# Edge filter of a fused transformer kernel: grey values kept for all images, halo rows in one product per filter

## The edit

Each of the eight images gets grey values of its own: six of them lie in the second halves of `ks` and `qs`, which no stack fills until image 1's, and two in `prob`. The two cross matrices per tap are gone; instead the crossing rows of an image are copied in three column shifts into six partitions by two small transfers, and one product with a six-row matrix (`corner`) per filter adds them. The pixel loads of all images are issued ahead of the stores and stacks of image 0. Images 2 to 5 are filtered before the ring, images 6 and 7 in it. The second set of kind rows is written after the edges of image 5.

```diff
     h, mv, rstd, bn, ident, eps = G["h"], G["mv"], G["rstd"], G["bn"], G["ident"], G["eps"]
-    OFFS = (-1, 0, 1, 1 - P, P - 1)
+    OFFS = (-1, 0, 1)
     scratch = nc.dram_tensor("parts_dram", [3, 3, C, T], BF16, kind="Internal").ap()
...
     FIRST = -(-NR // EARLY)
-    TAPS = [(f, kx) for f in range(2) for kx in range(3)]
+    TAPS = [(f, kx) for f in range(2) for kx in range(4)]
+    BESIDE = 6
...
         j, n = divmod(r - len(PREPARE), len(TAPS))
-        return (j + 3, n) if 0 <= j < B - 4 else (None, None)
+        return (j + BESIDE, n) if 0 <= j < B - BESIDE else (None, None)
...
         pix = in_prob(2, 3, 2, IMG).rearrange("p (u c a n) -> p u c a n", u=2, c=3, a=2)
-        gray = in_prob(2, 2, IMG + 2).rearrange("p (u a n) -> p u a n", u=2, a=2)
         mag = in_prob(2, 2, 2, IMG).rearrange("p (u f a n) -> p u f a n", u=2, f=2, a=2)
-        band = in_prob(2, 3, 3, P).rearrange("p (f k o n) -> p f k o n", f=2, k=3, o=3)
+        band = in_prob(2, 3, P).rearrange("p (f k n) -> p f k n", f=2, k=3)
+        corner = in_prob(2, P)[0:6].rearrange("p (f n) -> p f n", f=2)
         masks = in_prob(len(OFFS), P).rearrange("p (o n) -> p o n", o=len(OFFS))
+        k1 = ks[:, 1].rearrange("p k h t -> p (k h t)").bitcast(F32)
+        q1 = qs[:, 1].rearrange("p h t -> p (h t)").bitcast(F32)
+        GW, SW = 2 * (IMG + 2), 2 * IMG
+        grays = [(k1[:, 0:BESIDE * GW], 0), (in_prob(B - BESIDE, GW), BESIDE)]
+        side_rows = [(q1[0:6, 0:BESIDE * SW], 0), (in_prob(B - BESIDE, SW)[0:6], BESIDE)]
+        def place(areas, i, width):
+            area, first = areas[i >= BESIDE]
+            return area[:, (i - first) * width:(i - first + 1) * width].rearrange("p (a n) -> p a n", a=2)
+        def gray_of(i):
+            return place(grays, i, GW)
+        def side_of(i):
+            return place(side_rows, i, SW)
         wn = [w.rearrange("p (a c) -> p a c", a=KC) for w in
...
         wTd, wTe = sig("w0_turned"), sig("w0_copied")
-        al_done, vp_ready, ks_ready, vz = sig("al_done"), sig("vp_ready"), sig("ks_ready"), sig("vz")
+        al_done, vp_ready, ks_ready, vz = sig("al_done"), sig("vp_ready"), [sig(f"ks_ready{b}") for b in range(2)], sig("vz")
         taps_in, text_in, kinds_made, mx_zero = sig("taps_in"), sig("text_in"), sig("kinds_made"), sig("mx_zero")
         pix_in = [sig(f"pix_in{u}", 48) for u in range(2)]
+        side_in = [sig(f"side_in{i}") for i in range(B)]
+        side_zero, corner_in = sig("side_zero"), sig("corner_in")
         masks_done, ident_done, bands_done, borders = sig("masks_done"), sig("ident_done"), sig("bands_done"), sig("borders")
...
                 image(0)
+                sp.wait_ge(side_zero.sem, 2)
+                sp.dma_start(corner[0:3, :, P - 1], scharr[:, 0, 2, :].rearrange("f b -> b f"), allow_slow_non_contiguous=True).then_inc(corner_in.sem, 16)
+                sp.dma_start(corner[3:6, :, 0], scharr[:, 0, 0, :].rearrange("f b -> b f"), allow_slow_non_contiguous=True).then_inc(corner_in.sem, 16)
                 for n, w in enumerate((wq, wk, wkp, wv, wo)):
...
                              .rearrange("p a b -> p (a b)")).then_inc(alpha_in.sem, 16)
-                sp.wait_ge(kinds_made.sem, 4)
-                for b in range(2):
+                def kinds(b):
                     for kp in range(KINDS):
                         sp.dma_start(ks[NS:NS + 4, b, kp], kind_rows[:, kp].unsqueeze(1).to_broadcast([4, H0, T])
-                                     ).then_inc(ks_ready.sem, 16)
-                for i in range(2, 5):
+                                     ).then_inc(ks_ready[b].sem, 16)
+                for i in range(2, B):
                     image(i)
+                sp.wait_ge(kinds_made.sem, 4)
+                kinds(0)
                 store_parts(0)
-                for half in range(2):
-                    stacks(0, 0, half)
-                image(5)
-                image(6)
+                stacks(0, 0, 0)
+                stacks(0, 0, 1)
+                sp.wait_ge(edges_done.sem, edges_done.at(BESIDE, 0))
+                kinds(1)
                 for m in range(3):
                 stacks(1, 1, 0)
-                image(7)
                 for half in range(2):
...
                                    channel_multiplier=1).then_inc(ident_done.sem, 1)
+                pool.wait_ge(bands_done.sem, 18)
                 for kp in range(KINDS):
...
                     u, (f, kx) = i % 2, TAPS[n]
+                    gray, side = gray_of(i), side_of(i)
                     if n == 0:
                             pe.wait_ge(mag_done.sem, mag_done.at(i - 1, 0))
+                    if i == 0 and kx == 0:
+                        pe.wait_ge(bands_done.sem, 9 * (f + 1))
                     out = ps[:, 4 + 2 * u + f].rearrange("p (a c) -> p a c", a=2)
-                    g = gray[:, u, :, kx:kx + IMG]
-                    pe.matmul(out, band[:, f, kx, 0], g, start=(kx == 0), stop=False)
-                    pe.matmul(out[:, 0], band[:, f, kx, 1], g[:, 1], start=False, stop=False)
-                    mm = pe.matmul(out[:, 1], band[:, f, kx, 2], g[:, 0], start=False, stop=(kx == 2))
+                    if kx < 3:
+                        mm = pe.matmul(out, band[:, f, kx], gray[:, :, kx:kx + IMG], start=(kx == 0), stop=False)
+                    else:
+                        if f == 0:
+                            pe.wait_ge(side_in[i].sem, 32)
+                        mm = pe.matmul(out, corner[:, f], side, start=False, stop=True)
                     if n == len(TAPS) - 1:
...
-                pe.wait_ge(bands_done.sem, 30)
+                pe.wait_ge(corner_in.sem, 32)
                 for n in range(len(TAPS)):
...
                     freed.append((signal, n + 1))
-                for n in range(len(TAPS)):
-                    edges(2, n)
+                for i in range(2, BESIDE):
+                    for n in range(len(TAPS)):
+                        edges(i, n)
                 pe.wait_ge(rest_done.sem, rest_done.at(0, 3 * KC))
...
                         edges(i, n)
-                for n in range(len(TAPS)):
-                    edges(B - 1, n)
-                pe.wait_ge(ks_ready.sem, 64)
+                for b in range(2):
+                    pe.wait_ge(ks_ready[b].sem, 32)
                 pe.wait_ge(vp_ready.sem, 1)
...
+                def sides(i):
+                    gray, side = gray_of(i), side_of(i)
+                    act.wait_ge(gray_step.sem, gray_step.at(i, 3))
+                    act.wait_ge(side_zero.sem, 2 if i < 2 else 4)
+                    for a, row in ((1, gray[0:1, 1, 0:IMG]), (0, gray[P - 1:P, 0, 0:IMG])):
+                        shifted = bass.AP(row.tensor, row.offset, [list(row.ap[0]), [1, 3], [1, IMG]])
+                        act.dma_start(side[3 * (1 - a):3 * (2 - a), 1 - a], shifted).then_inc(side_in[i].sem, 16)
+                act.wait_ge(borders.sem, 3)
+                sides(0)
+                sides(1)
                 magnitudes(0)
                     act.copy(wT[:, n].rearrange("p k c -> p (k c)"), ps[:, n % 4]).then_inc(wTe.sem, 1)
-                act.wait_ge(borders.sem, 5)
                 roots(0, 1)
+                sides(2)
                 magnitudes(1)
...
                     high_part(0, n, (KC + n) % 4)
+                    if n < 5:
+                        sides(n + 2)
                 for n in range(2):
                     copy_v(0, 0, n, (4 * KC + n) % 4)
-                magnitudes(2)
+                sides(7)
+                for i in range(2, BESIDE):
+                    magnitudes(i)
                 for r in range(FIRST):
...
                         magnitudes(i)
-                magnitudes(B - 1)
-                roots(2, B)
+                    if edges_before(r, 4) == B - 1:
+                        roots(2, B)
                 act.wait_ge(h_edge.sem, h_edge.at(B, 0))
...
                     u = i % 2
-                    g = gray[:, u, :, 1:IMG + 1]
+                    g = gray_of(i)[:, :, 1:IMG + 1]
                     dve.wait_ge(pix_in[u].sem, pix_in[u].at(i // 2, 48))
-                    if i >= 2:
-                        dve.wait_ge(edges_done.sem, edges_done.at(i - 1, 0))
                     dve.tensor_scalar(g, pix[:, u, 0], GRAY[0], None, ALU.mult).then_inc(gray_step.sem, 1)
...
                 dve.memset(eps[:], EPS).then_inc(borders.sem, 1)
-                for u in range(2):
-                    for c in (0, IMG + 1):
-                        dve.memset(gray[:, u, :, c:c + 1], 0.0).then_inc(borders.sem, 1)
+                dve.memset(corner, 0.0).then_inc(side_zero.sem, 1)
+                dve.memset(side_rows[0][0][:, 0:2 * SW], 0.0).then_inc(side_zero.sem, 1)
+                for area, _ in grays:
+                    dve.memset(area.rearrange("p (n w) -> p n w", w=IMG + 2)[:, :, 0:IMG + 2:IMG + 1], 0.0
+                               ).then_inc(borders.sem, 1)
                 dve.memset(mx[:], 0.0).then_inc(mx_zero.sem, 1)
...
```

(35 more changed lines are left out.)

## The program it belongs to

```python
gray = jnp.einsum('bchw,c->bhw', x, w)[:, None]          # x: (8, 3, 256, 256)
edges = jax.lax.conv_general_dilated(gray, scharr, window_strides=(1, 1), padding='SAME', ...)
edge = jnp.sqrt(jnp.square(edges)).sum(axis=1) / 2
h = jnp.concatenate([edge, txt], axis=1)                 # (8, 384, 256)
h = h + attention(layernorm(h), W_Q, W_K, W_V, W_K_prime, W_O, alpha)
...
```

## Baseline

| | us |
|---|---|
| median of 3 runs | 1941.53 (1939.67 to 1943.0) |
| profiled execution | 1939.7 |
| its span | 1937.9 |
| TensorE busy in the span | 1780.5 (92%) |
| VectorE busy | 1008.1 (52%) |
| ScalarE busy | 674.1 (35%) |

### One profiled run, no edit

One profiled execution on the slowest core, in us unless ns is written; L12 is line 12 of the kernel. 1 busy time (PEld: TensorE's weight loads), 2 busy tenths in 40 slices (PEclk: granted clock), 3 DMA queues, 4 the chain that ended last, 5 costly groups with the idle time before them and its releaser, 6 DMA issues. The chain is left out here.

```text
span 1937.9 us, 29556 instructions
## 1 busy us (share of the span) xinstructions
PE 1780.5 (92%) x10095; PEld 1156.9 (60%) x10095; DVE 1008.1 (52%) x2080; ACT 674.1 (35%) x1287; POOL 409.3 (21%) x417
## 2 busy tenths in 40 slices
PE   6798999989999996899957999998999999999997
PEld 4454344444444433577743566666667667999997
DVE  4586778768777875788845544452321111222221
ACT  2104656556565674455522322332211110111110
POOL 1300210211201000798821221111032120101010
PEclk9899999999999997999988999999999999999999
DMA  5943436435444212000029100000010002242211
GB/s 135 167 66 38 75 63 87 75 40 96 73 57 78 36 58 86 1 0 0 0 69 342 35 0 0 0 1 1 1 41 25 24 33 93 102 164 101 98 35 32
DMA packets 112564, 117.53 MB, mean 61 GB/s; under 512 B 11470, under 2 KB 104400, under 8 KB 112209
## 3 DMA queue, kind: packets, MB, share of 16 engines
q1 hardware_dynamic: 99312, 87.93, 22.0%
q10 hardware_dynamic: 9504, 18.88, 2.7%
q0 software_dynamic: 3648, 9.46, 1.3%
HBM read 80.87 MB, written 35.29 MB: 60 GB/s over the span
## 5 line engine op out<-in xcount | busy, mean ns | idle before, releaser
L795 DVE TENSOR_REDUCE mx<-ps_a 128x1 f32<-128x384 f32 x768 | 384.5, 551 | 87.0 <-PE ps_a L501 84.9
L699 ACT ACTIVATE prob<-ps_a 128x768 f32<-128x768 f32 (+1 forms) x512 | 306.2, 650 | 116.6 <-PE ps_a L514 116.5
L501 PE MATMUL ps_a<-ks,qs 96*128 96x384 bf16 x768 | 214.6, 334 | 19.4 <-DMA ks<-parts_dram 9.9
L514 PE MATMUL ps_a<-qs,ks 100*128 100x384 bf16 x768 | 207.6, 330 | 10.3 <-issue 5.1
L1966 PEld LDWEIGHTS ps_e<-xTr,w 128*128 128x128 f32 x1792 | 206.0, 193 | 2.2 <-issue 0.8
L1966 PE MATMUL ps_e<-xTr,w 128*128 128x128 f32 x1792 | 206.3, 276 | 0.6 <-DVE xTr L2139 0.6
L1902 PE MATMUL ps_e<-xT_all,w 128*128 (+1 forms) x512 | 169.8, 491 | 0.9 <-ACT xT_all L1993 0.9
L501 PEld LDWEIGHTS ps_a<-ks,qs 96*128 96x128 bf16 x768 | 61.5, 98 | 172.8 <-DVE mx L795 101.6
L525 PE MATMUL ps_a<-prob,vp 128*32 128x384 f32 x1536 | 163.3, 498 | 0.0
L1902 PEld LDWEIGHTS ps_e<-xT_all,w 128*128 128x128 f32 x512 | 97.5, 192 | 66.5 <-issue 1.8
L2029 ACT ACTIVATE gel_r<-ps_e 128x512 f32<-128x512 f32 x56 | 33.4, 597 | 281.1 <-PE ps_e L1966 281.1
(11 more groups left out here) (241 smaller groups left out, 2642.5 us busy)
## 6 DMA issues: line engine op xcount, KB each, us to landing
ks<-parts_dram SPq DMA_DIRECT2D x192, 96.0 KB, 6.7
w<-in_L_ffn_W_dram ACTq DMA_DIRECT2D x18, 1024.0 KB, 7.6
parts_dram<-parts SPq DMA_DIRECT2D x24, 576.0 KB, 3.7
qs<-parts_dram SPq DMA_DIRECT2D x96, 96.0 KB, 4.2
prob<-in_x_dram SPq DMA_DIRECT2D x24, 256.0 KB, 5.8
w<-in_L_ffn_W_dram SPq DMA_DIRECT2D x6, 1024.0 KB, 12.1
grouped_x<-empty_row SPq DMA_DIRECT2D x1, 4352.0 KB, 24.2
grouped_h<-empty_row SPq DMA_DIRECT2D x1, 4240.5 KB, 35.0
```

Source lines behind the costliest of these rows:

```text
L501: mm = pe.matmul(ps[:, r % 3, 0:T], qs[0:NS, b, u // 2, t * P:(t + 1) * P], ks[0:NS, b, u % 2, u // 2], start=True, stop=True)
L514: mm = pe.matmul(ps[:, 4 + t, 0:T], ks[0:NS + 4, b, kp, hh, t * P:(t + 1) * P], qs[0:NS + 4, b, hh], start=True, stop=True)
L699: act.activation(prob[:, g % 2, j, ts.start:ts.stop], ps[:, 4 + ts.start:4 + ts.stop, 0:T], ACT.Exp).then_inc(exp_done.sem, 1)
L795: dve.tensor_reduce(at, ps[:, r % 3, 0:T], AX.X, ALU.max).then_inc(ring_free.sem, 1)
```

## Measured

| | before | after |
|---|---|---|
| median of 4 runs, us | 1941.78 (1939.67 to 1943.0) | 1912.67 (1909.91 to 1913.98) |
| span of the profiled execution, us | 1937.9 | 1908.1 |
| first ring products, us from the start | 73.96 | 73.57 |
| first tap between ring products | 94.38 | 94.02 |
| second row of maxima done (start of its last step) | 153.46 | 136.00 |

The account below looks back on a forecast made before the run. TensorE was taken to set the pace between ring products (2.21 us against VectorE's 1.49). Gains of 2 + 17 + 2 + 12 = 33 us, less 2 for small copies, gave 31 us less: 1910 us, range 1900 to 1924.

Parts of the forecast that it names:

- The ring: Score-product steps after the first ones: 24 taps at 2.21 us become 16 pieces and 8 bare steps, 17 us less.
- Behind the ring: Between the second row of maxima and the turn's first inputs: the last image's remaining work goes, 12 us less.
- Up to the ring: Opening stage before the first ring products: the ring begins at about 72 us, 2 us earlier.
- Image 0's low parts: Ahead of the ring: the last of them come about 8 us earlier, no longer waiting behind image 1's edges and bands.
- The first steps of the ring: Start of the ring: the grey values of image 4 leave these steps, 2 us less.
- The allowance of 2 us for the small copies: Deduction from the gain for sixteen side-row copies and their waits, seen by TensorE once per image: 2 us.
- the front part: Stretch through the ring's first steps: ring begins 2 us earlier, and its first steps take 2 us less.
- What follows the stage: Everything after the opening stage: claimed to be the same work, only started earlier, with no gain of its own.

## Review

### Why the prediction was right

The kernel became 29.1 us faster (ratio 0.9849, interval 0.9832 to 0.9866), where 31 us were forecast. The main cause is that TensorE's filter work left the places where it set the pace. With the short product and the new order four images instead of one are filtered ahead of the ring of score products (30.5 us), and the ring begins no later than before. The room is TensorE's wait of 9.87 us for transfers, the 10.3 us of the one image that stood there, and 10.5 us by which image 0 is through earlier. The ring is then paced by VectorE and nothing but VectorE's last small steps stands behind it. Neither part does this by itself. With the new order but the old cross products the kernel was 8.0 us faster than before; with the short product but the old order, 0.8 us, in a run that lost some 5 us to a late copy of image 0's side rows. Even with these it would stay far below the 29.1 us that both give together.

- **The ring, 17 us forecast.** A tap between two groups of ring products made the step 2.21 us, and I expected about 1.55 us with the narrower product and 1.45 us without one. Measured were 17.1 us (59.1 to 42.0), and VectorE's idle time ahead of the maxima fell from 11.1 to 1.4 us. With the old products in the new order the same stretch took 47.4 us, with the new product in the old order 58.8 us. So fewer images in the ring make most of it (11.7 us). By VectorE's account the 17.1 us are 9.7 us of waiting, 5.5 us of grey values made elsewhere and 2.0 us of one image's sum and moments; the forecast had counted it as TensorE's pace alone. It had 53 and 36 us for the stretch where 59.1 and 42.0 were measured, both 6 us too low, so the agreement of the difference is in part luck; in the ring after the change VectorE is busy 5.0 us with other work than maxima.
- **Behind the ring, 12 us forecast.** Measured were 13.1 us: the time from the last maxima to the first inputs of the turn fell from 13.9 to 0.7 us. With image 7 alone put behind the ring again the first inputs came 9.7 us later and the ratio went from 0.9849 to 0.9880, some 6 us, with intervals that overlap slightly.
- **Up to the ring, 2 us forecast, 0.4 measured.** The step that failed is the price of the six-row product, which I took for 0.86 us as for any full product, and so 6.9 us for an image. It takes 1.05 us, and the pass before it is stretched too: a filter takes 3.82 us, an image 7.64, four images 3 us more than I counted. With the same matrix and rows filled up to 128 with zeros a filter took 3.44 us, the four images 27.5 us as forecast, the ring began 3.65 us earlier and the kernel took 1904.5 us. The weight loads show the place: at both ends of the small product they start after an idle time of 0.76 us, elsewhere of 0.24. The Trainium skill, page "TensorEngine Tiling (Array Packing)", section "Key Properties", says that a change of tiling mode drains TensorE; the 0.38 us that a filter loses in this trace with 6 rows, and not with 128, agree with that, if six rows select another mode, which no run here shows by itself. The Trainium skill, page "TensorE: Matmul & The Clock Gate", section "Why this matters for your kernels", says that a single product over 32 rows takes the same time as one over 128; this trace has 0.64 us against 0.59 for one pass of 6 rows, and a longer way from one product to the next, so the measurement decides against it for products that alternate.
- **Image 0's low parts, 8 us earlier forecast.** They came 4.9 us earlier (51.92 to 46.99). Two rows there are longer than elsewhere: the second and third step of the grey values woven between them took 2.19 us instead of 1.42, at the same time as GpSimd's work on the parts, and the last high part came behind the issue of image 6's side rows on ScalarE's queue (2.35 us from 44.06). No run takes either away. It cost nothing, as TensorE was at work on the edges until 73.57 us, and with 128 rows the ring began at 69.92 without a wait.
- **The first steps of the ring, 2 us forecast, none measured.** Leaving out the grey values of image 4 relieved VectorE (17.4 us busy of 20.4 before, 15.8 after), but each projection of image 1 still waits for the low part before it (0.4 to 0.7 us, four times), so the steps hang on that chain. The granted clock was 0.77 in the first 4 us. With 128 rows, and also with the old cross products, it was 1.00 and the steps took 1.1 us less. The other 0.9 us of the forecast showed in no run.
- **The allowance of 2 us for the small copies.** TensorE waited for one of them once, 1.09 us at image 0. The allowance hit the total only because the front part was forecast 3.6 us too good (4 against 0.4); the misses cancel in part, and that is luck.
- **What follows the stage.** 30.6 us at the start of the turns became 29.8 us at the end of the span: the later work did start earlier and stayed the same within 0.8 us. This does not hold everywhere: with the new order and the old cross products 10.3 us at the start of the turns became 7.5.

The tempting short forecast, 2.7 us less product work in each of eight images and so 21 us, would have been right in sign for the wrong reason: put alone into the old order that work was worth 0.8 us, in the new order some 19 us (ratio 0.9948 with the cross products, 0.9849 without).

### What to carry to other kernels

Ask of each stretch which engine paces it, and judge a shorter operation together with where it is put: here a shorter product was worth 0.8 us where transfers and VectorE set the pace and a copy of its own came late, and some 19 us in an order in which TensorE's work sets the start of the ring. Look behind the last step of a pipelined stage, where a chain of products, copies and moments stands alone; one image moved out of it was worth 9.7 us at the first turn and some 6 us of the kernel. And where a product over a few rows stands between products over 128, try it filled up with zeros: here that gave some 7 us. Not every difference in rows costs this: from a product over 128 rows to a ring product over 96 it was 0.86 us, the same as from one full product to the next.

### What the runs showed of the hardware

- A product over 6 partitions between products over 128 is slower than one over 128 with zeros: 1.05 against 0.86 us for the pair of passes, 3.82 against 3.44 us for a filter of four products.
- The granted clock of TensorE stood at 0.50 (1.2 GHz) when the ring began before the change (74 to 78 us, behind a wait of 9.87 us). With the six-row product put alone into the old order it was 0.50 from 63 to 72.4 us, without any product, and 0.51 from 110 to 120 us, behind a stop of 1.98 us. So time saved on TensorE ahead of a wait can come back in part as slower products behind it: there the wait ahead of the ring was 12.72 us and the ring's first steps took 21.0 us at a mean clock of 0.85, before 20.4 us at 0.90. The Trainium skill, page "TensorE: Matmul & The Clock Gate", section "Why this matters for your kernels", says that an idle gap between bursts of products, if long enough, brings the clock down to half; the traces agree at the wait ahead of the ring. Less expected was 0.77 in the kernel after from 73.6 to 77.6 us, behind edges without a gap but with six-row products in them, where the kernel with 128 rows and the one with the old cross products had 1.00. No run shows what in the six-row products does it.
- In the last 10 us of the ring after the change the clock was 0.50 as well, with TensorE busy 8.27 us of them, and it did not slow the maxima: nineteen took 8.89 us, 0.47 us each, and at the full clock twelve took 5.81 us, 0.48 us each.
